# A two-layer conditioned attention block on eight cores: layer 1's silu as one ScalarE pass, v's bias in TensorE, probabilities in two units, loads regrouped

## The diff under test

- Layer 1's silu is one ScalarE pass from PSUM with the Silu function, with scale and shift applied in it, in place of an affine pass, a tanh pass and a VectorE pass. One written activation (`silu_set`) loads the function's table ahead of it. The output product of a tile starts on its first half when that half is done.
- v's bias in layer 1 is added by products of one row in TensorE; ScalarE takes v out of PSUM with the mask as scale, and GpSimd no longer prepares a masked bias.
- The probabilities are transposed, copied and multiplied in two units of one bank each, with semaphores of their own.
- Layer 0's q and v are two products with two loads in place of one; the first tile of x and the small columns are one load, as are the condition and a mask; v's weights go on the other queue.
- In layer 0 the all-masked case is handled in the column that sums k's weights, not in the reciprocal.
- All places, banks and fills are set anew (314 places); 13 fill products in place of 64.

```diff
+FILM_PART = (0.5, 1.0)
 CHUNKS = E // P
...
 START = {
     "pe": dict(
-        x_t0=(6, 24, 30, 41),
-        k0=(10, 36, 42, 60),
-        qv0=(17, 35, 61, 74),
-        film0=(87,),
-        film_t0=(100,),
-        out0=(139, 148, 162, 170),
-        v1=(197, 214, 216, 228),
-        probs_t=(226, 235, 241, 251),
-        y1=(246, 247, 255, 266),
-        y_t1=(265, 271, 281, 289),
-        out1=(287, 290, 295, 300),
+        x_t0=(6, 18, 23, 51),
+        k0=(11, 29, 42, 81),
+        q0=(13, 35, 60, 89),
+        v0=(19, 70, 90, 117),
+        film0=(50,),
+        film_t0=(71,),
+        out0=(109, 140, 169, 193),
+        v1=(152, 181, 239, 257),
+        probs_t0=(205, 231, 252, 266),
+        probs_t1=(209, 238, 255, 271),
+        y1_0=(220, 245, 272, 278),
+        y1_1=(221, 246, 273, 281),
+        y_t1=(280, 282, 298, 304),
+        out1_0=(291, 299, 305, 308),
+        out1_1=(294, 306, 309, 311),
...
     "act": dict(
-        probs0=(208, 224, 237, 248),
-        probs1=(206, 222, 234, 245),
-        probs_t=(231, 239, 250, 260),
-        film1=(268, 275, 285, 293),
-        tanh1=(280, 283, 291, 297),
+        v1=(175, 199, 248, 270),
+        probs0=(200, 227, 249, 263),
+        probs1=(190, 223, 251, 265),
+        probs_t0=(212, 236, 261, 275),
+        probs_t1=(217, 243, 259, 277),
+        silu_set=(279,),
+        film1=(286, 293, 301, 307),
...
 FILL = {
+    "x_t0": (2, 0, 0, 0),
     "k0": (5, 0, 0, 0),
-    "qv0": (0, 2, 0, 0),
-    "out0": (14, 0, 9, 0),
-    "probs_t": (0, 2, 7, 0),
-    "y1": (2, 0, 0, 0),
-    "y_t1": (0, 0, 15, 0),
-    "out1": (3, 0, 0, 5),
+    "out0": (2, 0, 0, 0),
+    "out1": (4, 0, 0, 0),
 }
...
-            sp.dma_start(x_all[:, 0, :], x[:, 0, :]).then_inc(x_in[0], 16)
-            sp.dma_start(small_sb[:, :], small).then_inc(small_in, 16)
-            sp.dma_start(x_all[:, 1:TILES, :], x[:, 1:TILES, :]).then_inc(x_in[1], 16)
-            sp.dma_start(mask1_add[:, :], mask1).then_inc(mask1_in, 16)
-            sp.dma_start(cond_sb[:, :], cond).then_inc(cond_in, 16)
+            sp.dma_start(first_sb[:, :], first).then_inc(first_in, 16)
+            sp.dma_start(x_rest_sb[:, :, :], x_rest).then_inc(x_rest_in, 16)
+            sp.dma_start(by_seq_sb[:, :], by_seq).then_inc(by_seq_in, 16)
+            sp.dma_start(wv0_sb[:, :], wv0).then_inc(wv0_in, 16)
             sp.dma_start(film_w[0][:, :, :], film_w0).then_inc(film_w_in[0], 16)
             sp.dma_start(w1_sb[:, :], w1).then_inc(w1_in, 16)
             sp.dma_start(film_w[1][:, :, :], film_w1).then_inc(film_w_in[1], 16)
...
-                for t in turn(step, start["qv0"]):
-                    take("qv0", t, v0_ready)
-                    keep_warm("qv0", t)
+                for t in turn(step, start["q0"]):
+                    take("q0", t, q0_biased)
+                    keep_warm("q0", t)
                     pe.wait_ge(x_t0_ready, t + 1)
                     if t == 0:
-                        pe.wait_ge(wqv0_in, 16)
-                    by_token(bank("qv0", t)[:, :], x_t[:, t, :, :], wqv[0]).then_inc(qv0_ps, 1)
+                        pe.wait_ge(wq0_in, 16)
+                    by_token(bank("q0", t)[:, 0:D], x_t[:, t, :, :], wq0_k).then_inc(q0_ps, 1)
+                for t in turn(step, start["v0"]):
+                    take("v0", t, v0_ready)
+                    keep_warm("v0", t)
+                    pe.wait_ge(x_t0_ready, t + 1)
+                    if t == 0:
+                        pe.wait_ge(wv0_in, 16)
+                    by_token(bank("v0", t)[:, 0:D], x_t[:, t, :, :], wv0_k).then_inc(v0_ps, 1)
...
+                    if t == 0:
+                        pe.wait_ge(first_in, 16)
+                        pe.wait_ge(v1_ones_ready, 1)
                     for s in range(SEQ):
+                        for odd in range(2):
+                            a = T * odd
+                            pe.matmul(bank("v1", t)[a:a + T, s * P:(s + 1) * P], ones_f[a:a + 1, :], bv1_par[a:a + 1, :], start=True, stop=False)
                         for k in range(HALVES):
                             for odd in range(2):
                                 c = D + odd * P
-                                mm = pe.matmul(bank("v1", t)[T * odd:T * odd + T, s * P:(s + 1) * P], x_t[:, t, k, T * s:T * s + T], wqv[1][:, k, c:c + P],
-                                               start=(k == 0), stop=(k == HALVES - 1))
+                                mm = pe.matmul(bank("v1", t)[T * odd:T * odd + T, s * P:(s + 1) * P], x_t[:, t, k, T * s:T * s + T], wqv1[:, k, c:c + P],
+                                               start=False, stop=(k == HALVES - 1))
...
-                for t in turn(step, start["probs_t"]):
-                    take("probs_t", t, probs_t_ready, 2)
-                    keep_warm("probs_t", t)
-                    for u in range(UNITS):
+                for u in range(UNITS):
+                    for t in turn(step, start[f"probs_t{u}"]):
+                        take(f"probs_t{u}", t, probs_t_ready[u])
+                        keep_warm(f"probs_t{u}", t)
                         pe.wait_ge(probs_ready[u], t + 1)
-                    for r in range(SLOTS):
-                        for half in range(HALVES):
-                            mm = pe.transpose(pair_bank("probs_t", t)[:, r * HALVES + half, :], probs[:, t % 2, r, half, :, :].rearrange("p o n -> p (o n)"),
-                                              ident[:, :])
-                    mm.then_inc(probs_t_ps, 1)
-                for t in turn(step, start["y1"]):
-                    take("y1", t, y1_ready, 2)
-                    keep_warm("y1", t)
-                    pe.wait_ge(probs_t_ready, t + 1)
-                    pe.wait_ge(v1_ready, t + 1)
-                    if t == 0:
-                        pe.wait_ge(v1_ones_ready, 1)
-                    for r in range(SLOTS):
-                        for half in range(HALVES):
-                            q = half * PH + r
-                            for odd in range(2):
-                                k = slice(T * odd, T * odd + T)
-                                for s in range(SEQ):
-                                    mm = pe.matmul(y1_heads(t, odd)[T * s:T * s + T, q, :], probs_t[k, t % 2, r, half, T * s:T * s + T], v1[k, t, s, q, :],
-                                                   start=True, stop=True)
-                    mm.then_inc(y1_ps, 1)
+                        for r in range(2 * u, 2 * u + 2):
+                            for half in range(HALVES):
+                                c = (r % 2 * HALVES + half) * P
+                                mm = pe.transpose(bank(f"probs_t{u}", t)[:, c:c + P], probs[:, t % 2, r, half, :, :].rearrange("p o n -> p (o n)"), ident[:, :])
+                        mm.then_inc(probs_t_ps[u], 1)
+                for u in range(UNITS):
+                    for t in turn(step, start[f"y1_{u}"]):
+                        if u == 0:
+                            take("y1", t, y1_ready, 2)
+                            keep_warm("y1", t)
+                            pe.wait_ge(v1_ready, t + 1)
+                            if t == 0:
+                                pe.wait_ge(v1_ones_ready, 1)
+                        pe.wait_ge(probs_t_ready[u], t + 1)
+                        for r in range(2 * u, 2 * u + 2):
+                            for half in range(HALVES):
+                                q = half * PH + r
+                                for odd in range(2):
+                                    k = slice(T * odd, T * odd + T)
+                                    for s in range(SEQ):
+                                        mm = pe.matmul(y1_heads(t, odd)[T * s:T * s + T, q, :], probs_t[k, t % 2, r, half, T * s:T * s + T], v1[k, t, s, q, :],
+                                                       start=True, stop=True)
+                        mm.then_inc(y1_ps[u], 1)
                 for t in turn(step, start["y_t1"]):
-                    take("y_t1", t, h_ready[1])
+                    take("y_t1", t, silu_half[1])
                     keep_warm("y_t1", t)
                     pe.wait_ge(norm_done["e"], t + 1)
                     transposes(bank("y_t1", t), yn[:, t, :]).then_inc(y_t_ps[1], 1)
-                for t in turn(step, start["out1"]):
-                    take("out1", t, out_ready)
-                    keep_warm("out1", t)
-                    pe.wait_ge(silu_ready[1], t + 1)
-                    if t == 0:
-                        pe.wait_ge(w1_in, 16)
-                    by_token(bank("out1", t)[:, 0:D], h_silu[:, t, :, :],
-                             wo[1]).then_inc(out_ps[1], 1)
+                for k in range(HALVES):
+                    for t in turn(step, start[f"out1_{k}"]):
+                        if k == 0:
+                            take("out1", t, out_ready)
+                            keep_warm("out1", t)
+                            if t == 0:
+                                pe.wait_ge(w1_in, 16)
```

(180 more changed lines are left out.)

196 lines of the change are left out of this document (91 added, 105 removed), and 2 rows, old and new, of the table film_w_in.

## The computation

```python
# layer 0: linear attention, softmax of q over channels, of k over tokens
xn = layernorm(x) * norm_scale + norm_bias
q, k, v = xn @ Wq + bq, xn @ Wk + bk, xn @ Wv + bv
k, v = where(mask == 1, -inf, k), where(mask == 1, 0, v)
attn = einsum('bhse,bhsd->bhed', softmax(k, over tokens), v)
y = einsum('bhtd,bhed->bhte', softmax(q, over channels), attn)
scale, shift = split(silu(emb) @ film_emb_W + film_emb_b)
h = (layernorm(y) * fs + fb) * (1 + scale) + shift
x = x + silu(h) @ film_out_W + film_out_b
# layer 1: 16 heads of softmax attention within each sequence
xn = layernorm(x) * norm_w + norm_b
q, k = xn @ q_w + q_b, xn @ k_w + k_b
att = softmax(einsum('bnhl,bmhl->bnmh', q, k) + (1 - mask) * -1e6, over m)
v = (xn @ v_w + v_b) * mask
y = einsum('bnmh,bmhl->bnhl', att, v)
scale, shift = split(silu(emb) @ emb_w + emb_b)
h = (layernorm(y) * w + b) * (1 + scale) + shift
out = x + silu(h) @ out_w + out_b
```

## Baseline

| | before |
|---|---|
| time, median of 3 runs | 82.51 us (82.22 to 83.87) |
| profiled execution: its own time, and the span of its slowest core | 83.05 us, 81.1 us |
| TensorE matmul busy | 71.9 us (89%) |
| VectorE busy | 56.6 us (70%) |
| ScalarE busy | 42.7 us (53%) |
| GpSimd busy | 29.0 us (36%) |
| chain that ended last | TensorE 55%, VectorE 15%, DMA 12%, ScalarE 10% |
| share of the chain on fill products (L369) | 2.8% |
| a product record of 512 columns (L379, layer 0 q and v), of 256 (L379, outputs) | 722 ns, 401 and 442 ns |
| mean granted clock of the profiled core | 0.979 |

### Profiler output for the unedited kernel

The page is one execution under the profiler, slowest core; times in us unless marked ns, Lnnn a source line. Parts: engine busy times, 40 slices in busy tenths (PEclk is TensorE's granted clock), DMA queues, the critical chain, the costliest instruction groups (busy, mean ns, idle before and its releaser), DMA issues.

```text
span 81.1 us, 2500 instructions; the slowest of 8 cores (78.4 to 81.1 us)
## 1 busy us (share of the span) xinstructions
PE 71.9 (89%) x976; PEld 54.5 (67%) x976; DVE 56.6 (70%) x168; ACT 42.7 (53%) x129; POOL 29.0 (36%) x76
## 2 busy tenths in 40 slices
PE   4976949999899999999977999999997997999950
PEld 4964823547674448495746987999785796888730
DVE  0060049599988788799969699999794775884540
ACT  0603030394299652687973627618096465697800
POOL 5459319289606533405664850000000007060000
PEclk9999999999999999999999999999999999956999
DMA  0969999998000000000000000000000000000231
GB/s 7 246 129 267 311 326 285 356 364 335 17 2 14 2 5 0 0 8 0 0 0 0 8 0 0 8 0 0 0 0 8 0 8 0 8 0 0 69 129 65
DMA packets 2109, 6.03 MB, mean 74 GB/s; under 512 B 425, under 2 KB 1193, under 8 KB 1714
## 3 DMA queue, kind: packets, MB, share of 16 engines
q1 hardware_dynamic: 1664, 4.31, 17.0%
q10 hardware_dynamic: 434, 1.58, 6.2%
HBM read 5.35 MB, written 0.52 MB: 72 GB/s over the span
## 4 chain that ended last, share of the span: by engine, by line
PE 55%; DVE 15%; DMA 12%; ACT 10%; issue 4%; ACTq 1%
PE psum L379 13%; DMA wqv_sb<-in_wqv 12%; PE psum L387 9%; PE psum L373 6%; PE psum L575 5%; PE psum L527 5%; ACT h L906 5%; PE psum L559 4%; ACT k_e L927 3%; PE psum L369 3%; PE psum L398 2%; PE psum L548 2%; DVE h_silu L613 2%; PE psum L470 2%; PE psum L541 1%
## 5 line engine op out<-in xcount | busy, mean ns | idle before, releaser
L897 ACT ACTIVATE x_t<-psum,small_sb 128x128 f32<-128x128 f32 x16 | 6.3, 455 | 11.0 <-PE psum L373 11.0
L906 ACT ACTIVATE h<-psum,film 128x64 f32<-128x64 f32 x32 | 10.3, 403 | 2.7 <-PE psum L373 2.5
L379 PE MATMUL psum<-wqv_sb,x_t 128*128 128x512 f32 x16 | 9.5, 722 | 1.1 <-DMA wqv_sb<-in_wqv 1.1
L826 POOL TENSOR_TENSOR e_var<-e_mv,eps_col 128x1 f32<-128x1 f32 x4 | 0.8, 209 | 21.6 <-DVE e_mv L790 21.6
L387 PE MATMUL psum<-x_t,w_sb 128*128 128x128 f32 x64 | 7.8, 278 | 0.0
L387 PEld LDWEIGHTS psum<-x_t,w_sb 128*128 128x128 f32 x64 | 7.4, 192 | 0.3 <-issue 0.3
L653 DVE BATCH_NORM_STATS2 z_stats<-x_all 128x6 f32<-128x256 f32 x4 | 1.6, 411 | 8.0 <-DMA x_all<-in_x 8.0
L369 PE MATMUL psum<-ones_bf 99*128 99x128 bf16 x64 | 6.3, 246 | 0.8 <-ACT probs_t L966 0.5
L369 PEld LDWEIGHTS psum<-ones_bf 99*128 99x128 bf16 x64 | 5.1, 112 | 1.7 <-ACT probs_t L966 0.7
L769 DVE TENSOR_REDUCE scores_max<-psum 128x8 f32<-128x512 f32 x8 | 5.1, 685 | 1.4 <-PE psum L548 1.4
L966 ACT COPY probs_t<-psum 128x512 f32<-128x512 f32 x8 | 4.3, 590 | 3.2 <-PE psum L559 2.8
(11 more groups left out here) (115 smaller groups left out, 161.2 us busy)
## 6 DMA issues: line engine op xcount, KB each, us to landing
film_w_sb<-in_film_w SPq DMA_DIRECT2D x2, 1024.0 KB, 15.4
w_sb<-in_w SPq DMA_DIRECT2D x1, 1024.0 KB, 15.9
wqv_sb<-in_wqv ACTq DMA_DIRECT2D x1, 768.0 KB, 9.4
wo_sb<-in_wo ACTq DMA_DIRECT2D x1, 512.0 KB, 14.3
out<-x_all SPq DMA_DIRECT2D x4, 128.0 KB, 2.0
x_all<-in_x SPq DMA_DIRECT2D x1, 384.0 KB, 9.4
wk_sb<-in_wk ACTq DMA_DIRECT2D x1, 256.0 KB, 3.6
mask_rows<-mask_parts SPq DMA_DIRECT2D x12, 1.0 KB
```

Source lines behind the costliest of these rows:

```text
L379: mm = pe.matmul(dst, x_t[:, k, :], weights[:, k, :], start=(k == 0), stop=(k == HALVES - 1))
L897: ins = act.activation(x_t[:, t, half, :], ps[:, half * P:(half + 1) * P], ACT.Identity, bias=column(f"norm_bias{layer}", half), scale=col ...
L906: ins = act.activation(h[:, t, half, T * s:T * s + T], part(half, s), ACT.Identity, bias=film[layer][:, 1, half, n:n + 1], scale=film[laye ...
```

## A guess before measuring

TensorE was taken to bound most of the span (busy 71.9 of 81.1 us), with the two ends bound otherwise. Gains of 1.3 us (start), zero (middle) and 1.9 us (tail) took 82.5 to 79.3 us; range 77.0 to 81.9 us.

## On the chip

Change in run time: -4.1%.

| | before | after |
|---|---|---|
| time, median of 4 runs each | 83.14 us (82.22 to 83.87) | 79.21 us (78.53 to 80.16) |
| ratio after to before | | 0.959, 95% interval 0.947 to 0.971 |
| profiled execution: its own time, span of its slowest core | 83.05 us, 81.1 us | 78.53 us, 76.6 us |
| TensorE matmul busy | 71.9 us (89%) | 68.8 us (90%) |
| VectorE, ScalarE, GpSimd busy | 56.6, 42.7, 29.0 us | 52.5, 44.5, 26.5 us |

The account below looks back on a forecast made before the run.

Parts of the forecast that it names:

- The sum: Whole kernel: start 1.3 us, middle zero and tail 1.9 us gained make 3.2 us, from 82.5 to 79.3 us.
- The start: Up to the first q product: the cut load leaves 384 KB less to wait for, counted as 1.3 us gained.
- The middle: Between the two ends: fills removed against products added and evictions moved, 0.3 us lost to 0.5 us gained, counted as zero.
- The split of q and v: In the middle: 256-column products instead of 512-column ones add about 1.3 us.
- The one-row products: In the middle: they add half as many records as v's own 64, so about 2.1 us.
- The tail: Last tile: tanh and VectorE pass go, half the product runs under silu, fewer tanh passes on ScalarE; 1.9 us gained.
- table load: In the tail on ScalarE: one load of 1.3 us, partly costing time, with about 1 us of idleness to hide in.
- The danger named: Long stretches of layer 1 run at the lower clock without fills, ending at 84.5 us; slower was given chance 0.08.

## Afterwards

### Why the prediction was right in its sum, and wrong in where the time came from

**The main cause.** The kernel fell from 83.14 to 79.21 us mainly because the new order of the tiles keeps TensorE at work almost without a gap from the first q product to the last product with v. In that stretch TensorE was idle for 3.0 us and did 3.0 us of fill products before, and 0.1 and 0.3 us after (medians of the cores). Every trace with the new order has the shorter middle, whatever the other parts are, and no trace with the old order has it. Medians of the eight cores, in us ("new" is as in the kernel after, "old" as in the kernel before):

| kernel | first q product at | from there to the last product with v | from there to the last addition |
|---|---|---|---|
| before | 11.3 | 58.3 | 7.8 |
| before, 10 fills for 64 | 11.1 | 58.2 | 9.1 |
| before, new silu | 11.2 | 58.5 | 7.0 |
| before, new loads | 11.2 | 58.1 | 9.0 |
| before, new silu and loads | 10.9 | 58.5 | 8.1 |
| after | 10.7 | 55.7 | 6.8 |
| after, old v bias | 10.8 | 53.8 | 6.8 |
| after, old loads | 12.2 | 56.3 | 6.8 |
| after, old silu | 10.9 | 55.9 | 11.0 |
| after, old silu, v bias and loads | 12.7 | 54.7 | 10.0 |

The new order is worth 3.6 to 4.7 us in the middle (54.7 against 58.3 with all old parts, 53.8 against 58.5 with new silu and loads), and the one-row bias products take 1.9 us of that back (55.7 against 53.8). Whether the gain reaches the end depends on two other parts: with the old loads the start loses 1.5 us, with the old silu the tail loses 4.2. So in total the new order gave nothing with silu, v's bias and loads put back (84.12 us, ratio 1.016), and silu and loads gave nothing under the old order (84.50 us, 1.029); with the new order, the new silu and loads and only v's bias as before the kernel took 76.22 us (0.921). The 9 us between the last two include a gap of 0.8 to 1.3 us in the tail, which only the old order with the new loads has and whose cause is not shown. "Order" here stands for places, banks and fills together with the two probability units and layer 0's all-masked case. Of these only the fills were changed alone, and the middle stayed the same without them.

**The sum: 79.3 us forecast, 79.21 measured.** Its errors went both ways, start and tail too high by 0.7 and 0.8 us and the middle too low by 2.5, and that they cancelled so closely is luck. The fall was forecast as 3.2 us from 82.5; it was 3.9 by the medians and 3.4 by the ratio.

**The start, forecast as 1.3 us gained by waiting for 384 KB less.** The first q product came 0.6 us earlier in the median of the cores, so the term was twice too large. The size of the load was priced, and not the wait for it: in the trace of the kernel before TensorE waited 1.1 us for this load on the slowest core (whose chain the forecast read), 0.4 and 0.6 us on two others and at most 0.1 on five.

```profile
PE psum L379 <- DMA wqv_sb<-in_wqv: 1.1, 1, 1.1
```

With the loads alone changed under the old order the first q product came 0.1 us earlier and the kernel was 1.7% slower (84.08 us). With them alone put back under the new order it took 82.50 us instead of 79.21: TensorE then waited 0.7 to 3.3 us for v's weights, and had no idle time later in which to catch up.

**The middle, forecast as zero.** This is the step that failed. It gave 2.5 us, more than half of the gain. The forecast counted work added and removed and treated the new order as neutral, but a change of order decides how much of the idle time can be used. The traces give the account: between the first q product and the last product with v, idle time and fills fell from 6.0 to 0.4 us, so 5.6 us of room was used. TensorE's other records cover 2.7 us more (55.2 against 52.5), the one-row products above all. That leaves 2.9 us, near the 2.7 by which the stretch is shorter. The split of q and v, forecast as 1.3 us, added about 0.5 (medians of 5.2 and 4.4 us of records against 9.1).

**The one-row products, forecast as 2.1 us.** Their records cover 3.5 us. With the old bias put back the kernel took 76.22 us, 3.2 us less by the ratios (about 2 to 4.5 with their intervals), and in the traces the last addition came 2.1 us earlier, since TensorE then waited 1.2 us for VectorE. The number of records was right (32), but each was priced at the 66 ns of TensorE's time that one of v's took, and they took 110 ns each. Moving v's eviction off VectorE bought nothing that TensorE's time did not cost more: this part makes the kernel slower.

**The tail, forecast as 1.9 us.** It gave 1.1 us in the median of the cores (7.85 us from the last product with v to the last addition before, 6.75 after), and 1.1 us (ratio 0.986) when silu alone was changed under the old order. On the slowest core it gave 1.7 us (8.41 to 6.74), since that core's clock was down in the tail before; so the term is 0.8 us too high as work saved and nearly right for the core that sets the time. The mechanism was right: tanh and the VectorE pass are gone and the product runs under the silu pass. The 1.28 us table load hid almost wholly, between the last copy of probabilities and the first silu pass:

```profile
63.48 1.07 ACT L992 COPY probs_t<-psum 128x512 f32<-128x512 f32 x2
64.57 1.28 ACT L996 ACT_TABLE_LOAD   x1
65.87 0.20 ACT L996 ACTIVATE functions<-ones_bf 1x1 f32<-1x1 bf16 x1
65.97 1.25 ACT L1005 ACTIVATE h_silu<-psum,film 128x64 f32<-128x64 f32 x4
```

The first column is the start, the second the length in us: the load begins 0.02 us after the copy ends, and the first silu pass starts about 0.2 us after its input is there (65.79 us), on a tile that is not the last.

**The danger named, that without fills the clock would fall.** It did not come true in this kernel (mean clock 0.955 to 1.0 over the eight cores, 13 fills), but it is real in the tail of the old order. There three of eight cores were granted a lower clock even with all fills, 0.54 on one of them from 69 to 72 us. With all but 10 fills taken out that kernel took 84.56 us (1.015, interval 1.000 to 1.030), and all eight cores were granted only 0.50 to 0.86 from 70 to 75 us; three of them were at 0.50, after TensorE had been idle for 1.0 of the 4 us before on one and for 0.4 on the other two. In the kernel after, TensorE was idle for 1.0 of the 4 us from 66 to 70 us on the slowest core too, and the clock stayed at 1.00. What makes the difference the runs do not show.

### What to carry to other kernels

Price a new order of stages by the room it can fill, idle time and fills together, and not as zero; then ask which inputs must be there for it, and how the last tile leaves it, since an order without gaps has no idle time in which a late load is made up for (0.7 to 3.3 us of waits here). Once the busiest engine has no gaps, each small product on it costs nearly its whole length, so take work off it even at the price of another engine: the one-row bias products cost 2 to 3 us to spare VectorE and GpSimd work that they had time for. Test a part both ways, put back in the new kernel and alone in the old one: here silu was worth 5.1 us one way and 1.1 us the other. And split each trace into start, middle and tail: totals that looked like an order worth nothing were a middle 3.6 us shorter, lost again at both ends.

### What the runs showed of the hardware

A record of a product over one row, with 64 by 128 results, lasted as long (293 ns) as one over 128 rows (285 ns), and in a busy stream each took 110 ns of TensorE's time. With the old silu in the new order, two more passes a tile (0.85 us), the clock fell in the tail on seven of eight cores, and four product records took 2.05 us instead of 1.08; on the eighth, with the same waits, it stayed at 1.00. A larger first load (83 KB of small columns joined to 128 KB of x) left the time of the first statistics where it was: 4.65 us before and 4.72 us after, medians of the cores.
